# Selection matrices counted per group, and waited for behind the group's residual product

### What does this kernel compute?

```python
z_node = x @ Wn.T                     # 100000 x 128
z_edge = edge_attr @ We.T
logits = z_node[src] @ a_src + z_node[dst] @ a_dst + z_edge @ a_e
e = leaky_relu(logits, 0.2)
ex = exp(e - segment_max(e, dst)[dst])
alpha = ex / segment_sum(ex, dst)[dst]
h = segment_sum(alpha[:, None] * z_node[src], dst)
out = layernorm(x + h)
```

### Which lines change?

The semaphore `select_ready` counts groups instead of units: VectorE raises it behind the second window of each group. TensorE waits for it in every group, behind the residual product of that group and ahead of the products with the selections; before, it waited once per unit, ahead of the residual product of the unit's first group. The wait that protects the weights `w_cols` is scaled accordingly (UG is 2).

```diff
@@ dve_rows, part 12
                 if k >= 4:
-                    v.wait_ge(select_ready, batches[k - 4][-1] + 1)
+                    v.wait_ge(select_ready, UG * (batches[k - 4][-1] + 1))
@@ dve_select
-            if w == windows(u) - 1:
+            if j == 1:
                 ins.then_inc(select_ready, 1)
@@ pe_agg
             at_least(pe, y_sb, n - 2)
-            if i == 0:
-                pe.wait_ge(select_ready, u + 1)
             nc.tensor.matmul(bank[:, 0:group_tiles(u) * D], ident[:, :],
                              x_tiles(u, GT * i, group_tiles(u)).rearrange("p k d -> p (k d)"), start=True, stop=False)
+            pe.wait_ge(select_ready, n + 1)
             for m, j in ((0, 0), (1, 0), (1, 1), (2, 1)):
```

### What does the profiler show before the change?

The page is one execution under the profiler, slowest core; times in us unless marked ns, Lnnn a source line. Parts: engine busy times, 40 slices in busy tenths (PEclk is TensorE's granted clock), DMA queues, the critical chain, the costliest instruction groups (busy, mean ns, idle before and its releaser), DMA issues.

```text
span 821.0 us, 18794 instructions
## 1 busy us (share of the span) xinstructions
PE 693.1 (84%) x5460; PEld 602.5 (73%) x5460; DVE 715.6 (87%) x3661; ACT 563.3 (69%) x1458; POOL 577.2 (70%) x625
## 2 busy tenths in 40 slices
PE   6955243699999999999999999999999998989992
PEld 5945233588888888888887888887888887778772
DVE  3858293779999999999999999999999999799784
ACT  2212121346888889888888888888889888788566
POOL 3577757777777777777777777777777777762264
PEclk9997566699999999999999999999999999899997
DMA  8686936843789788788788788788788789663336
GB/s 267 230 248 210 257 78 170 230 107 94 195 238 255 203 237 250 212 241 249 206 240 250 206 241 248 211 239 245 212 237 253 211 244 251 173 191 116 97 116 198
DMA packets 246692, 171.55 MB, mean 209 GB/s; under 512 B 16687, under 2 KB 236204, under 8 KB 246556
## 3 DMA queue, kind: packets, MB, share of 16 engines
q1 hardware_dynamic: 228588, 130.66, 55.4%
q0 software_dynamic: 17424, 35.73, 16.7%
q10 hardware_dynamic: 576, 3.93, 1.3%
HBM read 117.88 MB, written 52.79 MB: 208 GB/s over the span
## 4 chain that ended last, share of the span: by engine, by line
POOL 54%; issue 19%; DVE 10%; PE 7%; DMA 7%; SPq 1%; ACT 1%; ACTq 0%; DVEq 0%; POOLq 0%
POOL src_rows L382 51%; PE y_bank L993 3%; PE y_bank L988 3%; DMA src_rows<-in_x,src_cols 2%; DVE junk L826 2%; DVE select L976 2%; DMA x_ring<-dst_pad,start 2%; DMA rel_bc<-rel_rows 1%; SPq L376 1%; DVE x_ring L587 1%; DVE bn L1007 1%; POOL x_ring L435 1%; ACT x_ring L1063 1%; DVE match L857 1%; POOL x_ring L767 1%
## 5 line engine op out<-in xcount | busy, mean ns | idle before, releaser
L382 POOL DMA_INDIRECT src_rows<-in_x,src_cols x522 | 513.6, 984 | 165.9 <-issue 156.9
L993 PEld LDWEIGHTS y_bank<-zs_ring,select 128*128 128x128 f32 x2086 | 276.9, 193 | 70.3 <-issue 2.4
L1063 ACT ACTIVATE x_ring<-x_ring,shift,rstd 128x128 f32<-128x128 f32 x709 | 307.1, 486 | 0.0
L993 PE MATMUL y_bank<-zs_ring,select 128*128 128x128 f32 x2086 | 277.5, 276 | 0.0
L988 PE MATMUL y_bank<-x_ring,ident 128*128 128x384 f32 x520 | 217.8, 501 | 18.6 <-DVE select L976 18.5
L1007 DVE BATCH_NORM_STATS2 bn<-x_ring 128x6 f32<-128x128 f32 x780 | 218.1, 283 | 7.0 <-ACT x_ring L1000 6.7
L976 DVE TENSOR_SCALAR select<-node_iota,rel_cols,w_cols 128x256 f32<-128x256 f32 x522 | 215.4, 413 | 3.0 <-PE y_bank L993 3.0
L826 DVE CUSTOM_DVE_ANT_0 junk<-x_ring,v_dst_row 128x128 bf16<-128x128 f32 x780 | 214.8, 280 | 2.9 <-issue 1.4
L1000 ACT ACTIVATE x_ring<-y_bank 128x384 f32<-128x384 f32 x260 | 126.5, 487 | 101.2 <-PE y_bank L993 100.4
L808 PE MATMUL z_bank<-wn_v,src_t 128*128 128x129 f32 x1044 | 148.7, 288 | 2.5 <-issue 2.5
L800 ACT ACTIVATE src_t<-t_bank 128x512 f32<-128x512 f32 x131 | 77.9, 595 | 95.4 <-PE t_bank L793 95.0
(11 more groups left out here) (143 smaller groups left out, 316.1 us busy)
## 6 DMA issues: line engine op xcount, KB each, us to landing
x_ring<-in_x SPq DMA_DIRECT2D x130, 384.0 KB
out<-x_ring SPq DMA_DIRECT2D x130, 384.0 KB, 3.8
rel_bc<-rel_rows SPq DMA_DIRECT2D x130, 128.0 KB
x_ring<-in_edge_attr SPq DMA_DIRECT2D x9, 960.0 KB, 5.3
src_rows<-in_x,src_cols POOLq DMA_INDIRECT x522
x_ring<-in_edge_attr ACTq DMA_DIRECT2D x4, 960.0 KB, 6.0
rows_ring<-window_rows SPq DMA_DIRECT2D x9, 48.4 KB
window_rows<-x_ring SPq DMA_DIRECT2D x2, 195.0 KB, 4.4
```

What stands on the lines that cost most here:

```text
L382: pool.indirect_dma_start(out=src_rows[:, u % GR, w, :], out_offset=None, in_=x[:, :], in_offset=bass.IndirectOffsetOnAxis(ap=src_cols[:, ...
L993: last = nc.tensor.matmul(bank[:, m * D:(m + 1) * D], select[:, u % 2, 2 * i + j, (m - j) * P:(m - j + 1) * P], zs_ring[:, u % ZR, 2 * i + ...
L1063: ins = nc.scalar.activation(tile, tile, ACT.Identity, scale=rstd[:, j % 3, at:at + 1], bias=shift[:, j % 3, at:at + 1])
```

### How long did it take before?

| | before |
|---|---|
| median of 3 runs | 813.88 us (812.78 to 817.42) |
| profiled execution: time / span | 822.76 us / 821.0 us |
| granted TensorE clock, mean | 0.943 |
| TensorE matmul busy | 693.1 us (84%) |
| VectorE busy | 715.6 us (87%) |
| ScalarE busy | 563.3 us (69%) |
| GpSimd busy | 577.2 us (70%) |
| GpSimd gathers (line 382) | 522 of 984 ns; idle before them 165.9 us |

### Did it help?

The kernel now needs 1.3% more time.

The kernel after takes 826.76 us (median of 6 runs, 821.56 to 829.98), the kernel before on the same chip 816.47 us (6 runs). The ratio is 1.0131, 95% interval 1.0090 to 1.0173: slower by about 10.7 us, where 3.6 us less had been forecast.

What follows compares the result with a forecast made beforehand. GpSimd's back-to-back gathers were taken to bound the middle, TensorE's aggregation the end: 813.9 minus 3.8 us of selection waits, plus a few tenths for new waits, minus a few tenths of clock, about 810.3 us; range 806.5 to 814.5.

Steps and rivals of the forecast that it cites:

- the waits for selections go: After the gathers, three TensorE waits for selections are left, 3.8 us together; the change covers nearly all of each.
- So the middle gives at most about 1 us.: Before the last gather, issued at 733.6 us, shorter select waits don't bring it forward; at most about 1 us gained.
- the clock as a small credit: After the longest end wait, shorter idle might keep TensorE's clock up, returning 1 to 2 us; a few tenths counted.
- For most of the span this place bounds nothing.: TensorE's aggregation: 13.9 us idle in 25 waits, 200 to 690 us, yet GpSimd waited for transposes only 0.9 us.
- The way to a slower time that was named: Wait after the residual exposes 0.2 us in some 33 end groups, 6.6 us; near 818 us; chance of slower 0.10.

### Why was the prediction wrong?

The main cause: the change made the kernel 10.7 us slower (ratio 1.0131) because TensorE, less held back by selections, now waits in one gap of 2.6 to 2.7 us instead of about 0.45 us, once per batch of twelve units, for VectorE's split of the destination scores, and its granted clock falls behind that gap from 1.00 to 0.50. From 290 to 690 us the mean clock is 0.95 instead of 1.00. A fall at the long gap costs TensorE 1.4 to 3.0 us on the following unit (for one of them 6.94 us against 4.38), and VectorE and the gathers are then late: six batches in the middle take 378.56 us instead of 368.56. With ten useless products put into that gap alone, and all of the change in place, the kernel took 813.64 us, 0.9978 of before (0.9961 to 0.9994).

- *Right: the waits for selections go.* The forecast took 3.8 us of them out of the end; from 690 us on they fell from 4.6 to 0.9 us. With the clock held, by the filling or by moving the score products behind the aggregation (813.33 us), the kernel is about 2 us faster than before, about half of what was forecast, the second within its interval of no change. In the changed kernel itself the time from the last gather to the end shrank by 1.4 us only.
- *Wrong, and the step that failed: "So the middle gives at most about 1 us."* The forecast took TensorE's waits in the middle as off the path, since GpSimd hardly waited there (0.9 us), and from that it took any change of them to be harmless. Here, removing a wait on an engine that had slack didn't remove the slack; it moved it to the next wait. Waits for selections of 13.9 us between 200 and 690 us became 3.4, and the wait for the split scores grew from 4.2 us in 10 gaps to 23.3 us in 13. The middle then lost 10.0 us in six batches.
- *Also wrong: the clock as a small credit.* The forecast had read a residual pair of 1.49 us instead of 0.81 behind a wait of 1.89 us, and counted a few tenths for shorter idle. It didn't ask which idle would become longer. The same rows had the price of that.
- *Wrong: "For most of the span this place bounds nothing."* With the clock at 1.00 throughout the middle, ten extra products (2.2 us) once per batch in the kernel before, ahead of the products with the split scores, took it from 815.54 to 828.52 us. VectorE, busy 97% of the middle, then waited 7.1 us between 290 and 690 us for ScalarE's copies of TensorE's groups, a wait that the kernel before doesn't show there. What TensorE loses in one place of a batch mostly isn't caught up.
- *The way to a slower time that was named was another.* It had the wait inside a group break TensorE's back-to-back order, at 0.2 us a group. With the selections counted per group and the wait ahead of the residual product, thus none inside a group, the kernel took 827.11 us; with the whole change and the long gap filled, 813.64 us. No run shows the 0.2 us: what that wait costs is not seen in the time.

The Trainium skill, "TensorE: Matmul & The Clock Gate", section "HAM oscillation — how this bites in real kernels", tells of a kernel that waited for data in every tile of its loop and started each next tile at the lower clock. The trace agrees in kind: behind the long gap of each of the seven batches between 290 and 690 us the clock was at 0.50 of full. The Trainium skill, "TensorE: Matmul & The Clock Gate", section "The HAM clock gate (the "warmup" mystery)", has 1.2 and 2.4 GHz as the idle and the busy level of that clock. The trace agrees: from 552 to 558 us it is at half, and before and behind that at full.

From 290 to 690 us VectorE's waits rose from 7.2 to 15.8 us and those of GpSimd for the transposes from 0.6 to 7.1 us. How the 10.7 us are shared between the two was not separated.

### What carries over to other kernels?

Before a wait is loosened on an engine that isn't the bottleneck, ask at which wait its slack will gather next, and add up the gap there; here several short waits of TensorE were cheaper than a single long one. Read the granted clock in narrow windows beside the waits: here an average of 0.95 was 1.00 with about one fall to 0.50 per batch. A cheap test of the cause is useless matmuls in the gap alone, with the same matmuls elsewhere as a control.

### What did the runs show of the hardware?

- A gap ahead of the 48 products of three columns (1.2 us from start to start of what follows) was followed by half clock in some batches and not in others. In the changed kernel all seven gaps of 2.61 to 2.70 us there were followed by half clock. With the selections only counted per group, five of seven gaps of 1.9 us were. With the long gap filled, a gap of 0.92 us there was followed by half clock and one of 0.93 us by full clock. What decides is open.
- With the wait only moved behind the first residual product, a gap of 1.08 us between full products left the clock at full, while one of 0.85 us ahead of the 48 products was followed by half clock.
- Ten products of the identity (2.2 to 2.4 us) in the long gap kept the clock at 0.99 on average over the 400 us in which it was 0.95 without them.
